# Moving the projection of four query heads from the first stage into attention

### What does this kernel compute?

```python
def attention(x, wq, wk, wv, wo):
    q, k, v = x @ wq.T, x @ wk.T, x @ wv.T      # 32, 8 and 8 heads
    q = q * cos + rotate_half(q) * sin
    k = k * cos + rotate_half(k) * sin
    scores = einsum(q, k) / math.sqrt(HD)       # causal, each k/v head used by 4 q heads
    probs = softmax(where(causal, scores, finfo.min))
    return einsum(probs, v) @ wo.T

def ffn(x, weight, scale_param):
    row_scale = clip(mean(abs(weight), axis=1), 1e-08, None)
    binary_weight = sign(weight / row_scale[:, None])
    return nan_to_num((x @ binary_weight.T) * row_scale * scale_param, ...)

x = layernorm(x + attention(x, ...))
x = layernorm(x + ffn(x, ...))
```

### What was edited?

`QA`, the number of query heads projected in the first stage, goes from 16 to 12, so the 16 tiles of heads 12 to 15 join the 64 that are projected beside attention: 80 tiles, 2560 matmuls instead of 2048, over the same 605 pairs. The 33 sign units that stand beside query tiles follow each other at 1.25 tiles instead of 1.7 (the 31 beside V stay where they are). The loop that loads the weights of the first stage's heads and the two after them takes its length from `QA`. All other positions (`NTA`, `RA`, `MM_TO`, `DONE_AT`, `ROPE_A`, `RS_AT`, `BANK`) are worked out from these.

```diff
-QA = 16
+QA = 12
...
-UPOS = [V0 + 2 * u + 3 if u < 31 else Q0 + int(1.7 * (u - 31)) for u in range(NU)]
+UPOS = [V0 + 2 * u + 3 if u < 31 else Q0 + int(1.25 * (u - 31)) for u in range(NU)]
...
-            for h in range(18):
+            for h in range(QA + 2):
                 load_strip(h)
```

### Where does the old version spend its time?

How to read it: one execution, slowest core, us unless ns; L and a number is a source line. 1 busy time by engine, 2 the same in 40 slices (tenths; PEclk the granted TensorE clock), 3 DMA queues, 4 the chain that set the end, 5 groups by cost and what they waited for, 6 DMA issues and landing times.

```text
span 3792.8 us, 58159 instructions; the slowest of 8 cores (3775.5 to 3792.8 us)
## 1 busy us (share of the span) xinstructions
PE 3653.2 (96%) x18144; PEld 1761.4 (46%) x18144; DVE 1847.4 (49%) x2807; ACT 1178.8 (31%) x1563; POOL 1087.5 (29%) x1098
## 2 busy tenths in 40 slices
PE   5999999999999999999999999999999999999995
PEld 2448864444444444444434444444444444444442
DVE  0364567775677767777660111223221236566344
ACT  0003321110677777777760000111111011211100
POOL 2100000000333333333333333333333333333334
PEclk9999999999999999999999999999999999999997
DMA  9757986563456555556336444587873357677444
GB/s 161 122 106 199 231 232 174 158 177 98 84 102 121 100 111 115 111 105 115 124 106 248 154 165 144 176 247 224 233 229 119 111 170 238 208 236 234 150 156 136
DMA packets 256844, 609.92 MB, mean 161 GB/s; under 512 B 43296, under 2 KB 96544, under 8 KB 230688
## 3 DMA queue, kind: packets, MB, share of 16 engines
q1 hardware_dynamic: 178928, 410.34, 35.2%
q0 software_dynamic: 25344, 100.67, 17.6%
q10 hardware_dynamic: 52272, 95.18, 7.1%
HBM read 547.37 MB, written 192.94 MB: 195 GB/s over the span
## 4 chain that ended last, share of the span: by engine, by line
PE 80%; DMA 7%; DVE 4%; ACT 3%; issue 3%; POOL 2%; SPq 0%; ACTq 0%; DVEq 0%; POOLq 0%
PE ps_s L538 12%; PE ps_p L538 12%; PE ps_s L459 12%; PE ps_p L459 11%; PE ps_p L350 10%; PE ps_s L350 8%; DMA xtb<-xt 2%; DMA str<-wf_s 2%; PE ps_pv L350 2%; PE ps_den L350 2%; PE ps_pv L439 1%; PE ps_s L412 1%; PE ps_s L413 1%; PE ps_pv L441 1%; PE ps_s L345 1%
## 5 line engine op out<-in xcount | busy, mean ns | idle before, releaser
L350 PE MATMUL ps_p<-xtb,str 128*128 128x512 bf16 x2432 | 633.4, 380 | 0.0
L538 PE MATMUL ps_p<-yb,sgb 128*128 128x512 bf16 x2048 | 447.9, 379 | 0.0
L538 PE MATMUL ps_s<-yb,sgb 128*128 128x512 bf16 x2048 | 447.2, 379 | 0.0
L764 ACT ACTIVATE pr<-ps_s 128x1024 bf16<-128x1024 f32 x384 | 389.7, 1022 | 153.5 <-PE ps_s L413 130.9
L350 PE MATMUL ps_s<-xtb,str 128*128 128x512 bf16 x1472 | 328.9, 382 | 38.5 <-DMA xtb<-xt 38.5
L350 PEld LDWEIGHTS ps_p<-xtb,str 128*128 128x128 bf16 x2432 | 233.4, 98 | 255.7 <-issue 4.3
L1134 POOL TENSOR_TENSOR s<-s,z 128x512 f32<-128x512 f32 x124 | 157.6, 1271 | 558.6 <-DVE z L688 558.6
L538 PEld LDWEIGHTS ps_p<-yb,sgb 128*128 128x128 fp8e4 x2048 | 200.3, 98 | 243.0 <-issue 2.3
L538 PEld LDWEIGHTS ps_s<-yb,sgb 128*128 128x128 fp8e4 x2048 | 200.4, 98 | 241.6
L1117 POOL TENSOR_TENSOR s<-s,zt 128x512 f32<-128x512 f32 x124 | 157.5, 1270 | 539.8 <-DVE zt L670 539.8
L1077 POOL TENSOR_SCALAR_AFFINE_SELECT pr<-pr 128x512 bf16<-128x512 bf16 x256 | 176.3, 689 | 461.9 <-ACT pr L760 460.2
(11 more groups left out here) (140 smaller groups left out, 5133.6 us busy)
## 6 DMA issues: line engine op xcount, KB each, us to landing
wob<-wo_scr SPq DMA_DIRECT2D x32, 2048.0 KB, 9.7
sgb<-sg_scr SPq DMA_DIRECT2D x64, 1024.0 KB, 5.2
wvb<-wf_s SPq DMA_DIRECT2D x40, 1024.0 KB, 7.6
str<-wq_s POOLq DMA_DIRECT2D x32, 1024.0 KB, 11.1
wo_scr<-wo_s POOLq DMA_DIRECT2D x64, 512.0 KB, 7.2
zt<-xt SPq DMA_DIRECT2D x128, 256.0 KB, 7.5
z_scr<-zt ACTq DMA_DIRECT2D x128, 256.0 KB, 5.1
zl<-z_scr SPq DMA_DIRECT2D x128, 256.0 KB, 6.9
```

Of the source, the lines that this page charges most:

```text
L350: mm = te.matmul(bank(BANK[n]), strip(slot)[:, c * 128:(c + 1) * 128], XT[st // 2][:, c * 1024 + (st % 2) * 512:c * 1024 + (st % 2 + 1) * ...
L538: mm = te.matmul(bank(RING[t % 4]), SG[(t // 2) % 3][:, c * 256 + (o % 2) * 128:c * 256 + (o % 2) * 128 + 128], Y[:, (q % 2) * 16384 + c * ...
L764: sc.activation(pr[:], ps[:], AF.Exp, scale=ISCALE).then_inc(exp_out, 1)
```

### What were the times without the change?

| | |
|---|---|
| time, median of 3 (lowest to highest) | 3796.84 us (3793.24 to 3800.81) |
| time of the profiled execution | 3794.65 us |
| its span, slowest core | 3792.8 us (cores 3775.5 to 3792.8) |
| granted TensorE clock, by core | 0.988 to 0.991 |
| TensorE busy | 3653.2 us (96%), 18144 matmuls |
| VectorE busy | 1847.4 us (49%) |
| ScalarE busy | 1178.8 us (31%) |
| GpSimd busy | 1087.5 us (29%) |
| first attention scores to last | 953.0 to 1970.2 us |

### What did the forecast say?

The prediction took TensorE to bound the kernel in both stages. The moved 109 us cancel, 13 us of idle time comes back in attention and the first stage is charged 0 us: 3796.8 - 13 = 3784 us, range 3770 to 3797.

### Faster or slower?

The edit saved 0.97% of the run time.

The changed kernel takes 0.9903 of the time of before (95% interval 0.989 to 0.9916), 3760 us where before takes 3797 us. The profiled executions differ by 32.1 us: spans of 3760.7 and 3792.8 us. Some executions of the kernels here ran with a lowered clock on the four cores of one die or on all eight; times, ratios and intervals leave them out, and where a single other run was left there is no interval.

The account below looks back on a forecast made before the run.

Parts of the forecast that it names:

- The direction and the mechanism: First stage and attention: 109 us of moved matmuls cancel, TensorE idle time in attention is gained; faster by over 0.2%, chance 0.68.
- 13 us taken from the 23.3 us of listed waits: Attention: 13 us won back from TensorE's waits for VectorE (denominators, 15.7 us) and for GpSimd (products, 7.6 us).
- The argument for it: Attention: 0.18 us more TensorE work per pair; three pairs' worth, 0.5 us, covers most of the denominators' 0.5 us waits.
- The waits for query transfers: TensorE's three long waits for a transfer, 13.5 us for queries, were to stay.
- No charge for the first stage: First stage: VectorE gets tighter, 0.88 busy instead of about 0.73, but seven accumulator banks absorb the bursts: 0 us.
- The way in which I saw it end slower: First stage: weights in 48 tiles instead of 64, late units, TensorE held up some 25 us: 3812 us; slower had chance 0.08.

### Why was the prediction wrong?

**The direction and the mechanism were right.** The forecast was that moving matmuls cancels and that what is gained is idle time of TensorE in attention. The first stage shortened by 108.6 us, and attention grew by 76.7 us for the same 109 us of matmuls. That these matmuls fill waits is shown: with 512 matmuls added to attention and nothing moved, the kernel took 74.4 us longer for 109 us of work, and the denominators' waits fell from 15.7 us to 3.3 us.

**The step that failed is the size of the gain, 13 us taken from the 23.3 us of listed waits; it was 36.9 us.** The term was too small for two reasons.

First, the sum was made from listed idle time alone. In these traces a matmul of 512 columns is drawn 0.38 us long, but the next one can start 0.21 us after it. A wait is listed only with what exceeds the drawn end, about 0.17 us less than it costs, and a wait shorter than that is not listed at all. Counted from start to start, the denominators were late 73 times for 23.1 us in the kernel before, where the profile lists 32 times and 15.7 us. Over all of attention (medians of the six cores with every matmul on record) the starts are 73 us further apart than the columns need at 2.4 GHz, the granted clock of 1.00, and idle time shows 37 us of that. After the change it is 40 us, of which idle time shows 17 us. So 33 us were saved and 20 us of them show as idle time; the rest shows in the profile as *less busy time for the same matmuls*. (Some 5 us of the 73 and of the 40 us are lost to short stretches at the lower clock and not to waits.) By the matmul that came late, denominators went from 24 to 6 us, products from 20 to 10 us and scores from 22 to 15 us. Over the whole span the busy time fell by 16.4 us and the idle time by 15.7 us between the two profiled cores; core by core the busy time fell by 8 to 19 us.

The Trainium skill, Perfetto Trace Analysis, Identifying the Most-Contended Engine, says that the busy share of the matmul row is a poor measure of how near a kernel is to its limit, because matmuls are pipelined. The traces here agree: 18144 matmuls in both kernels, with 16.4 us between their busy times on the two profiled cores.

Second, I took little more than half of the listed waits. Of the 15.7 us for VectorE 12.9 us went, of the 7.6 us for GpSimd 4.3 us. The argument for it, some 0.18 us more work in each of about three pairs ahead of a denominator, against waits of 0.5 us, would have allowed for nearly all of the first. The waits for query transfers, which the forecast left as they were, did stay: 7.5 us before and 7.6 us after, the medians of eight cores.

**No charge for the first stage was right.** VectorE was forecast at 0.88 busy there and was at 0.86, and TensorE did not idle between 700 and 800 us. The row sums waited 0 to 8.8 us for VectorE (median 2.2 us), hardly more than the 0 to 5.9 us (median 1.7 us) of before. With the sign units dealt out more densely and all 16 heads kept in the first stage, the kernel took 3798.4 us in one run, as before. The way in which I saw it end slower, late units at a DMA share that rose to 0.75, did not happen.

**The main cause of the measured gain** is thus that 512 more projection matmuls, 4.2 instead of 3.4 a pair, cover the latency of the other engines in attention, which costs TensorE 33 us less there. With 256 more (14 heads in the first stage) the gain was 14.8 us, and with 640 more on top of the change next to nothing more was hidden: the kernel took 134 us more for 137 us of matmuls, and attention 129 us. Spreading the old 2048 matmuls unevenly in favour of the late places shortened attention by only 6.4 us, since the waits came up again where matmuls had been taken away.

**What makes up the latency** I had not asked. It is not the load of VectorE by its rotations: with these cut from 0.69 to 0.23 us an operation, the denominators' waits were 15.6 us as before. About half of the denominators' wait comes from GpSimd's multiplication (1.27 us). While it runs, VectorE's first addition of a half block takes 1.21 us instead of 0.28 us, and GpSimd's next mask, which the additions and the products need, starts about 1.2 us later. With that multiplication moved to VectorE, which thereby got more work, the waits fell to 7.2 us and the kernel without the change took 0.9957 of its time (0.9943 to 0.9972). That run removes the stretched additions and the delayed mask together, so how much each costs is not shown. Whether ScalarE's chain makes up the rest stays open, as do some 5 us between the measured gain and the gain in the two stages of the profiled executions (108.6 less 76.7 us), at the edge of the interval of 32 to 42 us.

### What carries over to other kernels?

Where an engine that is nearly always busy is interleaved with a chain of other engines, price a change from the distances between its instructions' starts, less the time that their columns need, and not from its listed idle time; here that was 73 us against 37 us in attention, of which the change won back 33 us. Filler work is partly free, and only until the waits are gone: the first 109 us cost 77 us of attention, the next 137 us cost 129 us of it. And look for operations that take a multiple of their usual time, as they name a cause that filler only hides.

### What did the runs show of the hardware?

- VectorE's addition of two bf16 tiles of 128x512 takes 0.42 us, and of 128x256 0.28 us (medians of those that overlap no GpSimd operation). Those of 128x512 that overlap GpSimd's mask and its multiplication took 1.35 us at the median.
- Which of the two starts first decides. In the kernel before, on the profiled core, 101 additions overlap one multiplication and no mask. All 72 that started after it were stretched, to 1.21 us at the median for half tiles and 1.38 us for whole ones, and ended some 0.15 us (half) or 0.28 us (whole) after the multiplication. The 29 that started ahead of it kept their 0.29 or 0.42 us.
- This bears out the Trainium skill, SBUF — State Buffer, "SBUF: two separate sides": VectorE with two SBUF inputs and a GpSimd operation that reads SBUF take turns on one shared pair of ports, and the later one is blocked for the whole instruction. The additions that came second grew by up to about 1.0 us beside a GpSimd multiplication of 1.27 us.
- An engine can be given more work and finish earlier: with 128 operations of 0.69 us added to VectorE and GpSimd's 128 of 1.27 us gone, TensorE waited 8.5 us less for VectorE's sums.
